# A four-layer graph network on one core: the edge network's block sum as products of 512 columns, with both halves added by VectorE

### What is the reference?

```python
def _L2_gnn_ref(x, edge_index, edge_attr, W1, b1, W2, b2, Wg, bg, gamma, beta):
    src, dst = (edge_index[0], edge_index[1])
    ei = jnp.concatenate([x[src], edge_attr], axis=-1)
    core = jnp.maximum(ei @ W1 + b1, 0.0) @ W2 + b2
    gate = jax.nn.sigmoid(ei @ Wg + bg)
    msg = gate * core
    agg = jax.ops.segment_sum(msg, dst, num_segments=x.shape[0])
    out = agg + x
    ...
```

### Which lines change?

`sum_up` makes one matmul per tile, whose moving side is the tile's high and low part side by side (512 columns), into all of `psM`, where it made two of 256 columns into the same 256 columns. VectorE adds the first and then the second half of `psM` to the node values, the second behind a wait for the first; the same holds in the loop of the extra blocks.

```diff
                                 if k == HALF - 1:
                                     dve.wait_ge(S["summed"], START + s + 1)
-                                    add_block(b0, psM[:, 0:D]).then_inc(S["added"], 1)
+                                    link(add_block(b0, psM[:, 0:D]))
+                                    add_block(b0, psM[:, D:2 * D]).then_inc(S["added"], 1)
                                     dve.wait_ge(S["added"], START + s + 1)
...
                                             dve.wait_ge(S["x_summed"], START + x + 1)
-                                            add_block(b0 + 1 + x - x0, psM[:, 0:D]).then_inc(S["x_added"], 1)
+                                            link(add_block(b0 + 1 + x - x0, psM[:, 0:D]))
+                                            add_block(b0 + 1 + x - x0, psM[:, D:2 * D]).then_inc(S["x_added"], 1)
...
                     def sum_up(out, onehots, half):
                         for j in range(SLOTS):
-                            for n in range(2):
-                                last = nc.tensor.matmul(out[:, 0:D], onehots[:, j, :], msg[:, half, j, n, :],
-                                                        start=(j == 0 and n == 0), stop=(j == SLOTS - 1 and n == 1))
+                            last = nc.tensor.matmul(out[:, :], onehots[:, j, :], msg[:, half, j, :, :].rearrange("e n d -> e (n d)"),
+                                                    start=(j == 0), stop=(j == SLOTS - 1))
                         return last
```

### Where does the old version spend its time?

One profiled execution on the slowest core, in us unless ns is written; L12 is line 12 of the kernel. 1 busy time (PEld: TensorE's weight loads), 2 busy tenths in 40 slices (PEclk: granted clock), 3 DMA queues, 4 the chain that ended last, 5 costly groups with the idle time before them and its releaser, 6 DMA issues. The chain is left out here.

```text
span 8189.3 us, 116510 instructions
## 1 busy us (share of the span) xinstructions
PE 5857.4 (72%) x25212; PEld 4407.0 (54%) x25213; DVE 5133.7 (63%) x9537; ACT 2727.8 (33%) x6027; POOL 4600.6 (56%) x4782
## 2 busy tenths in 40 slices
PE   3877787857366666689898898945767774677775
PEld 1446666645144445366666666624555553566664
DVE  4239999964433333477777777755666666577676
ACT  0125555533100001244444444433333331333332
POOL 0027777730277775276676767615666660766663
PEclk9989989878577777899999999966777776677777
DMA  3248888880133333244444444414444441544453
GB/s 115 110 167 261 261 263 259 261 207 8 46 105 105 105 104 79 88 127 120 121 125 119 126 119 124 121 38 133 140 136 132 141 137 33 162 143 148 145 147 95
DMA packets 440470, 1101.12 MB, mean 134 GB/s; under 512 B 102512, under 2 KB 177365, under 8 KB 439479
## 3 DMA queue, kind: packets, MB, share of 16 engines
q0 software_dynamic: 249344, 763.23, 33.2%
q1 hardware_dynamic: 190636, 333.56, 12.6%
HBM read 1014.51 MB, written 81.94 MB: 134 GB/s over the span
## 5 line engine op out<-in xcount | busy, mean ns | idle before, releaser
L779 POOL DMA_INDIRECT st_rows<-g_table,st_stage_idx x1632 | 1554.1, 952 | 774.9 <-issue 466.5
L886 POOL DMA_INDIRECT st_rows<-kv_table,st_stage_idx x832 | 844.3, 1015 | 346.4 <-issue 240.1
L2616 PE MATMUL st_psM<-st_msg,st_hot 128*128 128x273 f32 x3264 | 927.3, 448 | 149.3 <-issue 99.3
L1586 POOL DMA_INDIRECT st_rows<-p_table,st_stage_idx x816 | 799.3, 980 | 261.6 <-issue 163.9
L779 POOL DMA_INDIRECT st_rows<-h_table,st_stage_idx x816 | 775.7, 951 | 244.4 <-issue 237.2
L2616 PEld LDWEIGHTS st_psM<-st_msg,st_hot 128*128 128x128 f32 x3264 | 709.3, 221 | 325.6 <-issue 122.9
L1762 PE MATMUL st_psC<-st_w,st_rT 128*128 128x256 f32 x3264 | 816.3, 393 | 0.5 <-DVE st_whole L1669 0.5
L1762 PEld LDWEIGHTS st_psC<-st_w,st_rT 128*128 128x128 f32 x3264 | 589.1, 190 | 384.1 <-ACT st_rT L1718 203.0
L1659 DVE TENSOR_TENSOR st_pre<-st_psP,st_rows 128x512 f32<-128x512 f32 x816 | 524.2, 684 | 413.7 <-PE st_psP L1756 287.0
L1522 PE MATMUL st_psM<-st_rows,st_hot 128*128 128x256 f32 x1632 | 499.6, 475 | 379.4 <-DMA st_rows<-h_table,st_stage_idx 199.5
L1595 POOL TENSOR_TENSOR st_msg<-st_whole,st_msg 128x512 fp32r<-128x512 f32 x408 | 562.8, 1379 | 357.0 <-ACT st_msg L1722 352.2
(11 more groups left out here) (404 smaller groups left out, 11250.5 us busy)
## 6 DMA issues: line engine op xcount, KB each, us to landing
st_dst_row<-in_dst_row SPq DMA_DIRECT2D x310, 512.0 KB, 5.4
kv_table<-st_rows_out SPq DMA_DIRECT2D x25, 1560.0 KB, 5.6
st_ea<-in_ea SPq DMA_DIRECT2D x103, 256.0 KB, 2.6
st_rows<-g_table,st_stage_idx POOLq DMA_INDIRECT x1632
st_pens<-pen_table SPq DMA_DIRECT2D x208, 72.0 KB
st_rows<-kv_table,st_stage_idx POOLq DMA_INDIRECT x832
st_rows<-h_table,st_stage_idx POOLq DMA_INDIRECT x816
st_rows<-p_table,st_stage_idx POOLq DMA_INDIRECT x816, 3.5
```

The costliest lines, as they stand in the source:

```text
L779: pool.indirect_dma_start(out=rows[:, slot, j, :], out_offset=None, in_=table, in_offset=bass.IndirectOffsetOnAxis(ap=stage_idx[:, g, u * ...
L886: pool.indirect_dma_start(out=rows[:, slot, j, :], out_offset=None, in_=kv_table, in_offset=bass.IndirectOffsetOnAxis(ap=stage_idx[:, g, u ...
L1586: pool.indirect_dma_start(out=rows[:, u * SLOTS + j, :], out_offset=None, in_=p_table, in_offset=bass.IndirectOffsetOnAxis(ap=stage_idx[:, ...
L2616: last = nc.tensor.matmul(out[:, 0:MSG_W], onehots[:, j, :], msg[:, u, j, :], start=(j == 0), stop=(j == SLOTS - 1))
```

### How fast was the old version?

| what | value |
| --- | --- |
| median of three runs | 8193.29 us |
| the profiled execution's own time | 8191.12 us |
| its span | 8189.3 us |
| TensorE, VectorE, GpSimd, ScalarE busy over the span | 72%, 63%, 56%, 33% |
| stage of the edge network, 3423 to 5387 us: TensorE, VectorE, GpSimd, ScalarE busy | 1770.0, 1412.1, 1364.6, 941.7 us |
| granted clock of TensorE there, of full speed | 0.96 to 0.97 |
| TensorE waited for VectorE's `pre` there (matmul records) | 52.8 us, 118 times |
| VectorE waited for TensorE's `psP` there | 287.0 us, 126 times |
| VectorE's add waited for the sum of an extra block | 95.5 us, 24 times |
| the 16 matmuls of one extra block's sum, at 4400.20 us | 3.78 us |

### What did the forecast say?

The prediction took the edge network's pace to change hands between TensorE and VectorE twice per tile group. Its terms, 32 + 8 - 15, gave 25 us more, shaded to 22: 8215 us, range 8198 to 8235.

### What happened to the run time?

New time over old: 1.0051, so slower.

The changed kernel takes 8233.45 us in the median of 8 runs (8227.79 to 8239.17), against 8192.02 us (8181.3 to 8197.01) for the kernel before in 8 runs: 41.4 us more, a ratio of 1.0051 with a 95% interval of 1.004 to 1.0062. It is slower by half a per cent. The profiled execution has a span of 8236.0 us.

The account below looks back on a forecast made before the run.

Parts of the forecast that it names:

- The added 0.42 us stands on the path from the add over the next `pre` to TensorE's next product: Group boundary: one more VectorE add of 0.42 us, linked behind the first, delays TensorE's next product by about 0.45 us.
- At the other kind of boundary 0.28 us of slack takes up part of it: At the other 51 boundaries, `pre` ends about 0.28 us before TensorE's product starts, so the add costs only 0.17 us.
- The forecast's 32 us: Cost of the second add at the group boundaries: 51 x 0.45 us plus 51 x 0.17 us.
- Eight fewer matmuls save 0.1 to 0.2 us per group: In each block sum, eight of sixteen matmuls go, saving only cost per instruction: 10 to 20 us over 102 groups.
- The 24 ns of the forecast: Upper bound on each matmul's cost above its columns: 131 ns each, less 107 ns for 256 columns at 2.4 GHz.
- The extra blocks cost 11 us and give back 3: The 24 extra blocks wait serially for each second add, 11 us more, less some 3 us in their own sums.
- The other side, an end near 8184 us if VectorE's idle time takes up the second add: If TensorE paces the boundaries throughout, only saved matmuls and the extra blocks' 8 us count: near 8184 us.
- 15 us off and 8 us on: Two terms of the sum: 15 us saved by fewer matmuls, 8 us added by the extra blocks.
- 3 more for slack that didn't appear: Final shading of the summed loss from 25 to 22 us, because slack elsewhere may take some up.

### Why the prediction came out as it did

The forecast was 8215 us, 22 us above before, with slower by over 0.2% as the likeliest outcome and a range up to 8235 us. Measured were 8233.45 us, 41.4 us above before: the direction holds and the time is inside the range, near its upper end. The loss is nearly twice the forecast.

In what follows, `pre` is VectorE's first sum of a pair of tiles, without which TensorE can't go on to the next pair's product; `rel` is a small tile of 8 columns from which VectorE makes the one-hot matrices; the boundary is the stretch from one group of 1024 edges to the next, of which a loop turn has two; and an extra block is the further sum over 128 nodes that 24 of the 102 groups need.

**The main cause, stated outright.** The slowdown is the second add in VectorE's chain at the group boundary. With the narrow products put back and the second add kept, the kernel took 8240.07 us, 53.0 us above the kernel before on the same chip (8187.12 us); with the wide products kept and the second add left out it took 8175.5 us, 11.6 us below. 53.0 less 11.6 is the 41.4 us that the whole change measured; the agreement to the tenth is luck, as the trace of the stage gives 51.0 less 6.6 us against 40.6 us.

**"The added 0.42 us stands on the path from the add over the next `pre` to TensorE's next product": right.** The pair of adds takes 0.87 us where one took 0.42 us, and TensorE's wait for `pre` grew from 52.8 to 93.2 us in the stage of the edge network. That it is the place that costs is shown: with the adds moved ahead of the group's last pair of tiles, where VectorE waits for TensorE, groups with no extra block in them or ahead of them take no longer with two adds than with one (17.04 us both in the first group of a turn, 17.36 and 17.44 us in the second).

**"At the other kind of boundary 0.28 us of slack takes up part of it": wrong, and the step that failed.** The forecast looked at the first product that needs the delayed `pre`, which indeed came 0.33 us after that `pre` had ended, and there the slack did what was expected: TensorE's idle time ahead of it grew by 0.12 us only. But VectorE works without a pause from that `pre` through the messages, the copy of `rel` and the one-hot to the next `pre`, and TensorE's following product waited for that one already before the change (0.35 us idle, starting 0.06 us after `pre` ended). Ahead of it TensorE's idle time grew by 0.50 us. The slack was off the chain. Over the 78 groups whose predecessor has no extra block, the stretch from the group's first to its third product grew by 41.4 us, 0.53 us each, where the forecast had 0.45 and 0.17 us in turn, 0.31 us on average. The forecast's 32 us counted that for all 102 groups; at the 24 that follow an extra block, the add ahead of the block cost next to nothing, as told below.

**A term the forecast did not have: the copy of `rel` changed its length.** This copy of 8 columns takes 0.16 to 0.17 us as a rule. It takes 0.31 to 0.41 us where it starts 0.53 to 0.63 us into one of GpSimd's gathers (0.95 us each), and then it ends within 0.01 us of the gather. Overlap alone doesn't do it: copies that start in a gather's first or last 0.1 us take 0.16 to 0.17 us. Before the change 34 copies in the first groups of a turn were long and none in the second groups; after it none in the first and 40 in the second, as the shift by 0.46 us moved them against the gathers. So the boundaries with no extra block ahead grew by 0.36 us and 0.69 us instead of 0.46 us each; over the stage the copies cost 4.0 us more (22.4 us before, 26.4 us after). That the gather is the reason is read from the trace; no kernel was run to test it.

**"Eight fewer matmuls save 0.1 to 0.2 us per group": right in kind, too large.** The stretch from the sum's start to the next product went from 2.10 to 2.04 us on average, 6.4 us over 102 groups where 15 us were put in. Within a sum, at a granted clock of 1.00, matmuls of 256 columns start every 119 ns and those of 512 every 231 ns on average, 13 and about 18 ns above the 107 and 213 ns that 2.4 GHz gives. The cost above the columns is not the same for every instruction, as the forecast took it; here it is larger at the larger width, so halving the count saves about 8 ns per pair. The 24 ns of the forecast had in them the longer steps at the two ends of a sum, 0.22 us from the first matmul to the second and 0.21 us from the last to the next product. These don't go with the count: with the wide products they are 0.33 and 0.32 us, longer than the 0.23 us step by about as much. The Trainium skill, "TensorE: Matmul & The Clock Gate", section "Back-to-back issue gap", gives 262 and 518 cycles at 2.4 GHz as the isolated gap at these widths, which is 109 and 216 ns; the 119 and 231 ns measured here are longer, and the measurement decides.

**"The extra blocks cost 11 us and give back 3": right in size.** Their own second add costs 10.2 us in the 24 groups behind them (6.5 us up to the third product and 3.7 us more up to the sum). The second add of the group's own sum, which stands ahead of the extra block, cost next to nothing, where the forecast's 32 us held about 7 us for it: the next VectorE instruction, 8 columns of `rel`, waited for GpSimd's subtraction anyway and fell from 1.24 to 0.79 us, as much as the add had taken. It ends 0.02 to 0.03 us after GpSimd in all 24 cases before the change and all 24 after. With the narrow products put back and both second adds kept, the stretch that holds the extra block grew by 1.5 us over all 24. The extra sums' busy time fell from 85.1 to 80.3 us. They ran at a granted clock of 0.55 of full speed on average before the change and 0.60 after it, so part of that can be the clock. The Trainium skill, "SBUF — State Buffer", section "Who interferes with whom", says that of GpSimd and a VectorE `tensor_scalar` in a two-port mode the later one is blocked until the first has finished; the trace agrees, with GpSimd first by 0.05 us and by 0.50 us. No kernel was run to test it.

**The other side, an end near 8184 us if VectorE's idle time takes up the second add, did not come.** (By the forecast's own terms, 15 us off and 8 us on, it would be 8186 us.) VectorE's idle time at the boundary, 1.30 or 1.83 us, stands behind the add, and it was as long with two adds as with one. The 2.3 us in which VectorE waits for TensorE lie elsewhere, ahead of the group's last pair. Put there, two adds cost less than one at the old place: with the adds ahead of the last pair the kernel took 8119.26 us with two of them and 8108.0 us with one, against 8187.12 us before. About 60 us of each gain came from the 24 groups with an extra block, where the instruction on `rel` got ahead of GpSimd's subtraction and TensorE idled less; most of the rest came from the boundaries.

**Added up,** the stage grew by 41.4 us at the 78 boundaries without an extra block and by 10.2 us behind the extra blocks, and got back 6.4 us between the groups' sums and the next products and 4.1 us at the extra sums; with half a microsecond less elsewhere that is 40.6 us. The forecast had 32 and 11 less 15 and 3, and took off 3 more for slack that didn't appear.

### What carries over to other kernels?

Slack is to be read at the next place where the chain meets again, not at the first consumer: follow the delayed engine through its own instructions until it idles, and see who waits for it up to there. Trading instructions of one engine for work on another is decided by where the new work stands. 0.45 us cost over half a microsecond at this boundary and at most 0.05 us in a wait a few instructions earlier, so before adding work, look for the wait that could hold it, and before merging matmuls, take their cost from the step from one matmul's start to the next one's in the middle of the run, and not from the whole run divided by their number.

### What did the runs show of the hardware that was not expected?

- A VectorE `tensor_scalar` over 8 columns takes 0.17 us alone and up to 1.24 us when a GpSimd subtraction that reads SBUF started first: it ends when GpSimd ends. The second add ahead of it was then free.
- A VectorE copy over 8 columns takes 0.16 to 0.17 us alone. When it starts about 0.6 us into the 0.95 us of a GpSimd indirect DMA it takes 0.31 to 0.41 us and ends with it; in the first and the last 0.1 us of one it is not held up.
- At a granted clock of 1.00, fp32r matmuls of 256 columns start every 0.12 us, of 512 columns every 0.23 us, each with its own weight load; halving their number saved 3% of a sum, 0.06 us of 2.10 us.
- TensorE's clock fell in a wait of 4.05 us: the 24 extra sums behind it ran at 0.50 to 0.77 of full speed, 0.55 on average, while the groups' own sums ran at 1.00. With the wait cut to 2.20 us it was 0.77 on average, and 9 of 24 ran at 1.00.
- Moving one add of 0.42 us ahead by six VectorE instructions was worth 79.1 us, of which about 60 us lay in 24 extra blocks. The block's chain no longer met GpSimd (1.24 to 0.17 us), and TensorE idled 2.20 us instead of 4.05 us before it, 44 us in all; the extra sums, more of them at the full clock, gave 17 us.
